# Products for a running maximum as couples of 64 rows into two banks

### What is the reference?

```
x = x + cross_attention(layernorm(x), ctx)      # x 256 x 256, ctx 4096 x 192
    q = heads(x @ Wq); k = heads(context @ Wk); v = heads(context @ Wv)   # 16 heads of 64
    scores = einsum('bhid,bhjd->bhij', q, k) * 64 ** -0.5
    attn = softmax(scores, axis=-1)
    out = einsum('bhij,bhjd->bhid', attn, v) ... @ Wo + bo
x = x + self_attention(layernorm(x))            # 16 query heads of 16, one key head, causal
x = x + experts(layernorm(x))                   # top 2 of 8, and 2 shared
```

### What does the change do?

The two products of a couple (the two heads of the pair, same queries and same tokens) read the 64 rows of their head from `q_nat` and `k_hi` and write the two banks of one tensor. One VectorE reduction reads both banks and writes two maxima. `q_pad`, its zeros and its copies go. In a turn all couples use the same two banks, where before each product waited for the reduction two before it; the first pair alternates with the two score banks. In a turn a couple stands behind the scores of its step, except in the steps 18, 20, 22, 24 and 26, where it stands in front of them; none stands at a step's end.

```diff
+EARLY_MAX_STEPS = (18, 20, 22, 24, 26)
-MAXES = 2 * NQ * CHUNKS
+MAXES = NQ * CHUNKS
...
-        bank = [stack.enter_context(nc.psum_tensor(f"bank{i}", [P, 512], F32)) for i in range(8)]
+        def psum(name, banks):
+            return stack.enter_context(nc.psum_tensor(name, [P, banks, 512], F32))
+
+        score_both, others, max_both, last_bank = psum("score_both", 2), psum("others", 3), psum("max_both", 2), psum("last_bank", 1)
+        bank = [whole[:, i, :] for whole, banks in ((score_both, 2), (others, 3), (max_both, 2), (last_bank, 1))
+                for i in range(banks)]
...
+        def max_couple(m, former):
+            return max_both if former or m % 2 == 0 else score_both
...
-            const(pool.memset(q_pad[:, :, :], 0.0))
...
-                for a in range(2):
-                    r = slice(HD * a, HD * a + HD)
-                    dve.tensor_copy(q_pad[r, a, :], q_nat[r, 0, :]).then_inc(q_padded, 1)
...
-                def part_max(j):
-                    dve.wait_ge(max_ready, n * MAXES + j + 1)
-                    if former and j == 0:
+                if MAX_STEP <= t < MAX_STEP + MAXES:
+                    m = t - MAX_STEP
+                    dve.wait_ge(max_ready, n * MAXES + m + 1)
+                    if former and m == 0:
                         dve.wait_ge(max4_ready, n)
-                    banks = max_banks(former)
-                    dve.tensor_reduce(max_part[:, j % 4, j // 4:j // 4 + 1], banks[j % len(banks)][:, :], AX_X,
+                    dve.tensor_reduce(max_part[:, m % NQ::NQ, m // NQ:m // NQ + 1], max_couple(m, former)[:, :, :], AX_X,
                                       ALU.max).then_inc(max_taken, 1)
...
-            def max_scores(n, j, former=True):
+            def max_scores(n, m, former=True):
-                h, a, c = j % 2, (j // 2) % 2, j // 4
-                if a == 0 and h == 0:
+                h, c = m % NQ, m // NQ
+                if h == 0:
                     pe.wait_ge(k_hi_ready, n * CHUNKS + c + 1)
-                if j == 0:
-                    pe.wait_ge(q_padded, n * 2 + 2)
-                banks = max_banks(former)
-                if j >= len(banks) or former:
-                    pe.wait_ge(max_taken, n * MAXES + j - len(banks) + 1)
-                pe.matmul(banks[j % len(banks)][:, :], q_pad[:, a, h * P:(h + 1) * P], k_hi[:, tokens(CHUNK * c, CHUNK)],
-                          start=True, stop=True).then_inc(max_ready, 1)
+                if m == 0:
+                    pe.wait_ge(q_taken, n * 2 + 1)
+                if former:
+                    pe.wait_ge(max_taken, n * MAXES + m)
+                elif m >= 2:
+                    pe.wait_ge(max_taken, m - 1)
+                for a in range(2):
+                    r = slice(HD * a, HD * a + HD)
+                    ins = pe.matmul(max_couple(m, former)[:, a, :], q_nat[r, 0, h * P:(h + 1) * P],
+                                    k_hi[r, tokens(CHUNK * c, CHUNK)], start=True, stop=True)
+                ins.then_inc(max_ready, 1)
...
-                if maxes:
-                    max_scores(n, 2 * (t - MAX_STEP), former)
-                    if not former:
-                        max_scores(n, 2 * (t - MAX_STEP) + 1, former)
+                if MAX_STEP <= t < MAX_STEP + MAXES and not (former and t in EARLY_MAX_STEPS):
+                    max_scores(n, t - MAX_STEP, former)
...
                     weigh_former()
-                    if maxes:
-                        max_scores(n, 2 * (t - MAX_STEP) + 1, former)
...
                 for t in range(HEAD, TILES):
+                    if t in EARLY_MAX_STEPS:
+                        max_scores(p + 1, t - MAX_STEP)
                     scores(p, odd, t)
                     prepare(p + 1, t, lambda: weigh(p, t))
```

More of the change, by code:

```diff
@@ L82 @@
 ROWS_STEP = 29
-MAXES = 2 * NQ * CHUNKS
-IDENT_CONSTS, ZERO_CONSTS, QK_CONSTS, ALL_CONSTS = 6, 9, 11, 20
+MAXES = NQ * CHUNKS
+IDENT_CONSTS, ZERO_CONSTS, QK_CONSTS, ALL_CONSTS = 6, 8, 10, 19
 MAX_UNITS = float(np.array([MAX_UNIT] * 2, np.float16).view(np.float32)[0])
@@ L132, in build @@
         q_both = sb("q_both", [P, 2, 4, N], F16)
-        q_pad = sb("q_pad", [P, 2, N], F16)
         max_part = sb("max_part", [P, 2 * NQ, CHUNKS], F32)
@@ L210, in build @@
         q_ready, q_taken = sem("q_ready"), sem("q_taken")
-        q_padded = sem("q_padded")
         kv_ready = sem("kv_ready")
@@ L268, in wait_ctx_split @@
                 engine.wait_ge(ctx_pool_lo, j)
-        def max_banks(former):
-            return (*max_b,) if former else (*max_b, *score_b)
+        def max_couple(m, former):
+            return max_both if former or m % 2 == 0 else score_both
         def copy_buffer(m):
@@ L683, in split_queries @@
                                          ALU.mult, ALU.subtract).then_inc(q_taken, 1)
-                if not former:
-                    dve.wait_ge(consts, ZERO_CONSTS)
-                for a in range(2):
-                    r = slice(HD * a, HD * a + HD)
-                    dve.tensor_copy(q_pad[r, a, :], q_nat[r, 0, :]).then_inc(q_padded, 1)
             def prepare(n, t, odd=0, former=True):
@@ L692, in prepare @@
                     split_queries(n, former)
-                def part_max(j):
-                    dve.wait_ge(max_ready, n * MAXES + j + 1)
-                    if former and j == 0:
+                if MAX_STEP <= t < MAX_STEP + MAXES:
+                    m = t - MAX_STEP
+                    dve.wait_ge(max_ready, n * MAXES + m + 1)
+                    if former and m == 0:
                         dve.wait_ge(max4_ready, n)
-                    banks = max_banks(former)
-                    dve.tensor_reduce(max_part[:, j % 4, j // 4:j // 4 + 1], banks[j % len(banks)][:, :], AX_X,
+                    dve.tensor_reduce(max_part[:, m % NQ::NQ, m // NQ:m // NQ + 1], max_couple(m, former)[:, :, :], AX_X,
                                       ALU.max).then_inc(max_taken, 1)
-                maxes = MAX_STEP <= t < MAX_STEP + MAXES // 2
-                if maxes:
-                    part_max(2 * (t - MAX_STEP))
-                if maxes and not former:
-                    part_max(2 * (t - MAX_STEP) + 1)
                 if K_STEP <= t < K_STEP + (CHUNKS if former else POOL_K):
@@ L717, in prepare @@
                     values(n, V_STEPS.index(t - 1))
-                if maxes and former:
-                    part_max(2 * (t - MAX_STEP) + 1)
                 if t == M4_STEP:
```

### What does the profiler show before the change?

How to read it: one execution, slowest core, us unless ns; L and a number is a source line. 1 busy time by engine, 2 the same in 40 slices (tenths; PEclk the granted TensorE clock), 3 DMA queues, 4 the chain that set the end, 5 groups by cost and what they waited for, 6 DMA issues and landing times.

```text
span 525.6 us, 15255 instructions
## 1 busy us (share of the span) xinstructions
PE 496.6 (94%) x5678; PEld 389.8 (74%) x5678; DVE 410.3 (78%) x732; ACT 381.4 (73%) x723; POOL 328.8 (63%) x293
## 2 busy tenths in 40 slices
PE   3897999999999999999999999999999999889997
PEld 3455758886888688868886888688867888756796
DVE  6999488778877887788778877888788657768774
ACT  3664867887789778977897788778877899327511
POOL 7484946785678567856785679557955799500000
PEclk8899999999999999999999999999999999999999
DMA  8957941324132413241333133313331320000000
GB/s 218 240 118 196 274 116 27 84 60 111 27 84 64 104 29 83 72 97 29 82 78 91 31 81 83 87 36 76 87 81 41 70 64 2 2 1 1 2 1 20
DMA packets 25194, 40.08 MB, mean 76 GB/s; under 512 B 4528, under 2 KB 9392, under 8 KB 25136
## 3 DMA queue, kind: packets, MB, share of 16 engines
q1 hardware_dynamic: 25136, 39.23, 30.7%
HBM read 13.79 MB, written 0.26 MB: 27 GB/s over the span
## 4 chain that ended last, share of the span: by engine, by line
PE 75%; DVE 14%; issue 3%; ACT 3%; DMA 3%; SPq 2%; POOL 0%; DVEq 0%; ACTq 0%
PE bank L1047 12%; PE bank L1062 11%; PE bank L1124 9%; PE bank L1076 9%; PE bank L1140 9%; PE bank L1125 9%; PE bank L1150 5%; DVE max_part L698 4%; PE bank L1333 3%; DMA v<-in_ctx_tail 3%; DVE v L735 2%; DVE kv_hi L644 1%; PE bank L1341 1%; PE bank L1278 1%; PE bank L1027 1%
## 5 line engine op out<-in xcount | busy, mean ns | idle before, releaser
L491 POOL TENSOR_TENSOR probs_lo<-probs,probs_hi 128x512 f16<-128x512 f32 x248 | 291.4, 1190 | 114.8 <-ACT probs_hi L545 111.0
L540 ACT ACTIVATE probs<-bank 128x512 f32<-128x512 f32 x256 | 154.4, 603 | 53.8 <-PE bank L1125 42.7
L698 DVE TENSOR_REDUCE max_part<-bank 128x1 f32<-128x512 f32 x256 | 165.6, 683 | 15.8 <-PE bank L1076 15.8
L545 ACT ACTIVATE probs_hi<-bank 128x512 f16<-128x512 f32 x248 | 149.1, 601 | 0.0
L1124 PE MATMUL bank<-q_both,k_st 128*128 128x256 f16 x512 | 126.6, 274 | 6.7 <-DVE q_both L755 5.5
L1125 PE MATMUL bank<-q_both,k_st 128*128 128x256 f16 x512 | 126.3, 274 | 0.0
L1140 PE MATMUL bank<-v,probs_hi 128*128 128x129 f16 x1024 | 99.8, 221 | 2.0 <-DVE probs_hi L838 2.0
L1076 PE MATMUL bank<-k_hi,q_pad 128*128 128x512 f16 x256 | 94.3, 378 | 2.0 <-DVE max_part L698 1.8
L1140 PEld LDWEIGHTS bank<-v,probs_hi 128*128 128x128 f16 x1024 | 77.1, 99 | 25.3 <-DVE probs_hi L838 2.9
L1150 PE MATMUL bank<-v,probs_lo 128*128 128x65 f16 x1024 | 71.1, 193 | 0.6 <-POOL probs_lo L491 0.4
L1125 PEld LDWEIGHTS bank<-q_both,k_st 128*128 128x128 f16 x512 | 50.2, 98 | 16.3
(11 more groups left out here) (177 smaller groups left out, 760.5 us busy)
## 6 DMA issues: line engine op xcount, KB each, us to landing
k_st<-k_hi SPq DMA_DIRECT2D x128, 128.0 KB, 2.3
k_st<-k_lo SPq DMA_DIRECT2D x64, 128.0 KB, 2.3
kv_raw<-in_w_kv SPq DMA_DIRECT2D x9, 256.0 KB, 2.7
w_sb<-in_w SPq DMA_DIRECT2D x1, 1280.0 KB, 13.1
q_raw<-in_w_q SPq DMA_DIRECT2D x9, 128.0 KB, 2.6
probs<-in_ctx_main SPq DMA_DIRECT2D x2, 512.0 KB, 6.7
probs<-in_ctx_tail SPq DMA_DIRECT2D x4, 256.0 KB, 7.6
v<-in_ctx_main SPq DMA_DIRECT2D x2, 512.0 KB, 11.3
```

What stands on the lines that cost most here:

```text
L491: pool.tensor_tensor(probs_lo[:, t % PROBS, :], probs[:, t % PROBS, :], probs_hi[:, t % PROBS, :], ALU.subtract).then_inc(lo_ready, 1)
L540: act.activation(probs[:, t % PROBS, :], score_b[t % 2][:, :], ACT.Exp).then_inc(probs_ready, 1)
L545: act.activation(probs_hi[:, t % PROBS, :], score_b[t % 2][:, :], ACT.Exp).then_inc(hi_ready, 1)
L698: dve.tensor_reduce(max_part[:, j % 4, j // 4:j // 4 + 1], banks[j % len(banks)][:, :], AX_X, ALU.max).then_inc(max_taken, 1)
```

### What were the times without the change?

| | |
|---|---|
| time, median of 3 (lowest, highest) | 527.93 us (526.05, 528.5) |
| the profiled execution: time, span | 527.35 us, 525.6 us |
| granted TensorE clock, mean | 0.99 of full |
| PE busy | 496.6 us (94%) |
| DVE busy | 410.3 us (78%) |
| ACT busy | 381.4 us (73%) |
| POOL busy | 328.8 us (63%) |
| chain that ended last | PE 75%, DVE 14%, all others 3% or less |
| products for the maximum, L1076 | 256, mean 378 ns |
| their reductions, L698 | 256, 165.6 us busy, mean 683 ns |

### Faster or slower?

The kernel needs nearly the same time, 0.36% more.

The changed kernel takes 529.99 us (median of 13 runs, 528.46 to 532.29) where the kernel before takes 527.93 (13 runs, 526.05 to 529.51): a ratio of 1.0036, 95% interval 1.0018 to 1.0053. It is slower by 2 us: a small step, but the interval leaves 1 out.

A forecast was written before the change was run, and what follows sets the result against it. TensorE was taken to bound the stretches with maxima, VectorE the first pair's; gains of 1.1 to 1.8 us a turn, about 10 us in seven turns, plus 1.1 us in the first pair, gave 517.5 us, range 509 to 530.

The forecast's parts named there:

- The gain of 3.4 us a turn: TensorE, 16 key and value steps a turn: each couple costs one stream instead of two, 16 x 0.21 = 3.4 us.
- The halves run side by side: TensorE's products for the maximum: two halves of 64 rows overlap, so a couple costs one stream.
- The price of the change of shape: TensorE around each couple: changing between whole and half costs 0.1 us, leaving the six key steps 0.6 to 1.3 us gain.
- The value steps: Two value steps with the single buffer's wait take 3.5 us, before 3.58; five periods gain 0.1 us each, 0.5 us.
- The first pair: First pair, whose maxima VectorE bounds: shorter reductions gain 16 x 0.07 = 1.1 us.
- The way it could end slower: No overlap, or shape changes over 0.1 us both ways; buffer wait on top, 3.7 us a period; about 532 us; slower 0.18.
- The sum itself: Whole kernel: 1.1 to 1.8 us a turn, about 10 us in seven turns, plus 1.1 us of the first pair; 517.5 us.

### Why was the prediction wrong?

A turn is the work on one pair of heads. Sixteen of its 32 steps hold a couple, the two products of 64 rows for the running maximum: six key steps, each of which also prepares keys of the next pair, and ten value steps, every second of which prepares values. An early couple stands in front of its step's scores, a late one behind them.

I forecast 517.5 us (509 to 530); the kernel takes 529.99, 0.4% more than before. That it still falls inside the range, by 0.01 us, is luck: the forecast of a gain was wrong. The main cause, shown: changing TensorE's array between whole and half costs 0.20 us for each couple, in and out, and a couple saves 0.21 us. The gain of 3.4 us a turn is gone before any wait is counted. What makes the kernel slower than before is a second thing, the wait for the one buffer of two banks.

- **The halves run side by side.** Right: a couple of two products with 64 rows and 512 columns takes 0.39 us, where one whole product takes 0.38. Issued a second time in a row, a couple adds 0.21 us, one stream. The Trainium skill, page "TensorE: Matmul & The Clock Gate", says in its section "Why this matters for your kernels" that products with few rows, sliced into different row groups, run at the same time; the trace agrees.
- **The price of the change of shape, taken as 0.1 us a couple.** This step failed, and it carries the result. I had read it from the one odd-shaped group in the trace, which starts 0.1 us late and shows nothing behind it (one weight column on 128 rows, 128*1), and took that for the whole price. The changed kernel has a gap on both sides: 0.09 to 0.10 us in front of a couple, and the next product 0.11 us later than its stream allows. A small product of 64 columns put into the kernel before, 16 times a turn, cost 0.23 us with 64 rows and 0.03 with 128, so the change itself costs 0.20. With whole-array products in the changed kernel's order (537.88 us) the gaps were gone and the key step stayed at 2.30 us. So the six key steps gain nothing, where I had 0.6 to 1.3 us a turn. The Trainium skill, page "TensorEngine Tiling (Array Packing)", section "Key Properties", says that changing the tiling mode drains the engine. The trace agrees so far as time is lost on both sides of a couple. Whether the array empties in that time, or the weights (0.10 us a load) can't be loaded ahead across the change, no run here separates.
- **The value steps, taken as 3.5 us for two.** Wrong in the way of summing. I added up VectorE's chain over the two steps (3.5) and TensorE's work (3.16 to 3.4) and took the larger. But the two steps are two intervals between couples, and each takes the longer of two things: the cycle of the one buffer (0.44 us from a couple's start to its reduction's, 1.23 for the reduction, 0.14 to the next couple, 1.81 in all) or TensorE's own work. From an early couple to a late one the cycle rules over 1.66 of TensorE's, and from a late one to an early one TensorE's 1.89 rules. The sum is 3.70, more than either total, where two steps took 3.58 before. Even with a free change of shape these steps couldn't have gained: twice the cycle is 3.62 us, which is an estimate from these figures; no run tried it. With a reduction that reads half, the two steps took 3.55 us and the turn 0.66 us less (52.46 for 53.12); the kernel took 524.84 us, ratio 0.9942 to before. So the wait costs about 0.66 x 7 = 4.6 us (the medians differ by 5.15), and it alone separates the changed kernel from one that is a little faster than before.
- **A gain I hadn't seen.** Before, TensorE waited 0.53 us at the end of a turn for VectorE's copy into the stacked queries. VectorE now ends its work of the value steps 0.6 us earlier against TensorE's, and the wait is gone from six turns (5.5 us in all became 2.3). A shorter wait for ScalarE, 0.22 us, remains in its place, so 0.49 us a turn went. The balance of a turn is +0.66 for the buffer, +0.04 for the rest of the key and value steps, -0.49 here: +0.21, and 53.12 - 52.91 = 0.21 was measured. The +0.04 hides a new gap of 0.22 us: behind the last couple of a turn TensorE comes to a score bank before ScalarE has read it. Without that gap these steps would be somewhat shorter than before. This whole part is read from the traces; no run tried it.
- **The first pair, 1.1 us expected from its shorter reductions.** Not seen: in the traces its last reduction ends at 46.03 us where it ended at 45.12 before. The reductions stand there with idle times of 0.3 to 0.95 us between them, waiting for products that wait for the context and its halves; VectorE had done them before with two short breaks of 0.22 and 0.26. The start also varies from run to run: in the profiled run with the halved reductions, which leaves the first pair as it is, the same reduction ended at 50.16, 4.1 us later. So I don't put a number on it.
- **The way it could end slower** was named (a change of shape over 0.1 us on entry and again on exit, then a wait on top, 532 us), and that is what came, at 529.99 and with 3.70 us for two value steps, as it says; the gain that I hadn't seen makes it 2 us less. I gave a slower kernel 0.18, and a result within 0.5%, where 0.4% falls, 0.12. One odd-shaped group was all the trace had on the price, and the whole forecast of a gain hung on it; that deserved near even chances.
- **The sum itself.** 1.1 to 1.8 us in seven turns and 1.1 us of the first pair make 9 to 14 us, 514 to 519 us; the 517.5 lies within that and no error of it matters here.

What the early couples do is settled too: with all couples behind their scores the kernel took 540.03 us (one run) and two value steps 4.14. What was not tried is a second buffer of two banks, since all eight banks are in use, and couples of two key chunks behind one change of shape, which would need four banks.

### What carries over to other kernels?

Two products on halves of TensorE's rows save one stream, and getting the array to halves and back cost 0.20 us here, as much as a product of 480 columns streams (0.20 / 0.213 x 512): gather the half-row products in a row behind one change of shape, or leave them whole. When a buffer's chain and an engine's work compete, compare them interval by interval and add up the maxima. When a reduction reads several banks at once, the banks are one buffer; count the whole of product, reduction and release from one use to the next.

### What did the runs show of the hardware?

- A change of the array's shape and back: 0.20 us, about 0.10 in front and 0.10 behind, for 64 rows in place of 128. A group of shape 128*1 in the kernel before started 0.10 us late and cost at most 0.01 behind, so not every change of shape costs on both sides. The weight loads look different at a change too: those of the first product behind the couple (L1037 at 286.71) start when it does, while the next ones load a whole product ahead. From the list of weight loads of the changed kernel:

```profile
286.39 0.10 PEld L1069 LDWEIGHTS max_both<-k_hi,q_nat 64*128 64x128 f16 x2 [0.21 <-ACT k_hi L564]
286.71 0.10 PEld L1037 LDWEIGHTS others<-ctx_hi,kv_hi 128*128 128x128 f16 x1 [0.23 <-issue]
286.72 0.10 PEld L1037 LDWEIGHTS others<-ctx_lo,kv_hi 128*128 128x128 f16 x1
```

- The profile calls a TensorE that sits in such a gap busy: the gap from 286.30 to 286.39 lies inside the 0.27 us of the score product that started at 286.19, and PE busy rose from 94% to 95% though the couples stream 3.4 us a turn less. The gaps are seen only in the distances of the starts.
- VectorE's reduction over two banks in one instruction took 1.22 us, two over one bank each 1.28 in a row: joining them saves 0.06 us.
- From the end of a reduction to the start of the couple that waited for it: 0.14 us; from the couple's start to the start of its reduction: 0.44 us.
